# A fused DLRM tower on one core: rests and units of gathered rows turned through two shared PSUM banks, TensorE started with products of the identity, products of each block placed in a reordered program

### What is the reference?

```python
# 512 samples, 26 tables of 1000 to 125000 rows x 128 float32
e = jnp.stack([tbl_0[ids[:, 0]], ..., tbl_25[ids[:, 25]]], axis=1)
combined = jnp.concatenate([dense[:, None, :], e], axis=1)          # 27 features
interactions = jnp.einsum('bfd,bgd->bfg', combined, combined)
iu, ju = jnp.triu_indices(27, k=1)
z = jnp.concatenate([dense, interactions[:, iu, ju]], axis=1)
h = jnp.concatenate([z, dense], axis=1)                             # 607 columns
h = jnp.maximum(h @ W_top1 + b_top1, 0.0)                           # 512
h = jnp.maximum(h @ W_top2 + b_top2, 0.0)                           # 256
y = h @ W_top3
```

### What was edited?

- Rests and units now go through the same two banks of turn_ps in one order (rest, unit, unit of each block), and ScalarE copies both; a turn waits until the turn two before it has been copied. rest_ps is gone.
- gram_ps has two banks for each of its two buffers; the products of a sample still lie 28 wide in tiles of a fixed pitch, now 64 columns instead of 32.
- TensorE begins with 36 transposes of the identity. Hot table 0 comes in two halves with a semaphore each and does not wait for its ids, VectorE makes the first one-hot matrices ahead of the low half, and its memsets run before it waits for the ids.
- ScalarE places rests and units ahead of its copies of the products where it did so behind them. On TensorE layer 1 is cut into parts with turns between them, and layers 2 and 3 of the third tile run behind products(8).
- Of piece 7 ScalarE copies one quarter and VectorE three.

```diff
+WARM = 36
...
+def turn_of(what):
+    return 3 * int(what[1:]) if isinstance(what, str) else 3 * (what // 2) + 1 + what % 2
...
         turn_ps = psum("turn_ps", [P, 2, 512])
-        rest_ps = psum("rest_ps", [P, 512])
-        gram_ps = psum("gram_ps", [P, 2, quads, SLOTS])
+        gram_ps = psum("gram_ps", [P, 2, quads, 2 * SLOTS])
         layer1_ps = psum("layer1_ps", [P, 512])
-        layer2_ps = psum("layer2_ps", [P, 2, 512])
+        layer2_ps = psum("layer2_ps", [P, 512])
...
+        def turned_at(what):
+            return turn_ps[:, turn_of(what) % 2, :]
...
+        half_banks = [layer1_ps[:, :], layer2_ps[:, :], gram_ps[:, 0, quads // 2:, :].rearrange("p q c -> p (q c)")]
...
+        spare = [gram_ps[:, n, h * (quads // 2):h * (quads // 2) + 2, :].rearrange("p q c -> p (q c)")
+                 for n in range(2) for h in range(2)]
+        last_layer1_at = [layer1_ps[:, 0:P], turn_ps[:, 0, 0:P], turn_ps[:, 1, 0:P], spare[3]]
+        last_layer2_at = [spare[1], spare[2]]
+        last_layer3_at = spare[0][0:1, :]
...
-                act.dma_start(table_sb[:, 0, :], hot_tables[:, 0, :]).then_inc(hot_in[0], 16)
-                act.dma_start(dense_rows[:, :, :], dense.rearrange("(t p) d -> p t d", p=P)).then_inc(dense_in, 16)
+                act.dma_start(table_sb[:, 0, 0:half], hot_tables[:, 0, 0:half]).then_inc(hot_in[0], 16)
+                act.dma_start(table_sb[:, 0, half:], hot_tables[:, 0, half:]).then_inc(half_in, 16)
...
-                    act.wait_ge(turned, u + 1)
+                    act.wait_ge(turned, turn_of(u) + 1)
                     act.copy(unit_columns(u), turned_unit(u)).then_inc(placed, 1)
+                def place_rest(n):
+                    if n >= RING:
+                        act.wait_ge(gram_done, n - RING + 1)
+                    act.wait_ge(turned, turn_of(f"r{n}") + 1)
+                    at = ring_at(n)
+                    act.copy(slots[:, first_rest:FEATURES, at:at + BLOCK],
+                             turned_at(f"r{n}")[:, 0:P].rearrange("p (s b) -> p s b", b=BLOCK)).then_inc(placed, 1)
+                def place(what):
+                    if isinstance(what, int):
+                        place_unit(what)
+                    else:
+                        place_rest(int(what[1:]))
...
-                    act.wait_ge(hot_in[n], 32)
+                    act.wait_ge(hot_in[n], 16)
                     if n >= 3:
                         act.wait_ge(one_hot_used, HOT_PARTS * (n - 2))
                     for h in range(2):
                         own = slice(h * half, (h + 1) * half)
                         if n == 0:
+                            if h == 1:
+                                act.wait_ge(half_in, 16)
...
-                    for j in (0, 1):
+                    for j in ((0,) if n == 7 else (0, 1)):
...
                 pairs_of_act(0)
                 place_unit(5)
                 pairs_of_act(1)
+                place_rest(3)
                 place_unit(6)
+                place_unit(7)
                 pairs_of_act(2)
-                place_unit(7)
+                place_rest(4)
                 pairs_of_act(3)
                 place_unit(8)
+                place_unit(9)
                 layer1_relu(0, layer1_at)
-                place_unit(9)
                 pairs_of_act(4)
+                place_rest(5)
+                place_unit(10)
                 layer2_relu(0, layer2_at)
-                place_unit(10)
+                place_unit(11)
                 results(0, layer3_at)
                 layer1_relu(1, layer1_at)
-                place_unit(11)
                 pairs_of_act(5)
+                place_rest(6)
+                place_unit(12)
                 layer2_relu(1, layer2_at)
                 results(1, layer3_at)
-                place_unit(12)
                 place_unit(13)
                 pairs_of_act(6)
+                place_rest(7)
+                place_unit(14)
                 layer1_relu(2, layer1_at)
-                place_unit(14)
+                place_unit(15)
+                pairs_of_act(7)
+                pairs_of_act(8)
                 layer2_relu(2, layer2_at)
                 results(2, layer3_at)
-                pairs_of_act(7)
-                place_unit(15)
-                pairs_of_act(8)
                 layer1_relu(tiles - 1, last_layer1_at)
...
-                def place_rest(n):
-                    if n >= RING:
-                        dve.wait_ge(gram_done, n - RING + 1)
-                    dve.wait_ge(rest_turned, n + 1)
-                    at = ring_at(n)
-                    nc.vector.tensor_copy(slots[:, first_rest:FEATURES, at:at + BLOCK],
-                                          rest_ps[:, 0:P].rearrange("p (s b) -> p s b", b=BLOCK)).then_inc(rest_placed, 1)
...
+                def low_half(n, h):
+                    own = slice(h * half, (h + 1) * half)
+                    at = 2 * n + h
+                    dve.wait_ge(hi_banked, at + 1)
+                    nc.vector.tensor_tensor(table_lo[:, n % 3, own], table_sb[:, n % table_ring, own],
+                                            half_banks[at % 3], ALU.subtract).then_inc(lo_made, 1)
                 for i, (n, c) in enumerate(hot_list):
+                    if n == 0 and c == 4:
+                        low_half(0, 0)
+                    if n == 0 and c == 6:
+                        low_half(0, 1)
                     if c == 0:
-                        dve.wait_ge(hot_in[n], 32)
+                        dve.wait_ge(hot_ids_in[n], 16)
                     if i not in act_share:
                         if i >= ring:
                             dve.wait_ge(one_hot_used, i - ring + 1)
                         nc.vector.tensor_scalar(one_hot[:, i % ring, :], hot_ids_sb[:, n, :], row_ids[:, c:c + 1],
                                                 None, ALU.is_equal).then_inc(one_hot_dve, 1)
-                    if c == 1 and n + 1 < n_hot:
-                        low_part(n + 1)
-                    if c == 4:
-                        for r in rests_of(TURN_EARLY.get(n - 1, ())):
-                            place_rest(r)
+                    if c == (1 if n > 0 else 7) and n + 1 < n_hot:
+                        low_half(n + 1, 0)
+                        low_half(n + 1, 1)
...
-                    for j in (2, 3):
+                    for j in ((1, 2, 3) if n == 7 else (2, 3)):
...
                 pairs_of_dve(7)
+                pairs_of_dve(8)
                 fold(7)
-                pairs_of_dve(8)
                 fold(8)
...
+                def bank_free(what):
+                    if turn_of(what) >= 2:
+                        pe.wait_ge(placed, turn_of(what) - 1)
                 def turn_unit(u):
-                    if u >= 2:
-                        pe.wait_ge(placed, u - 1)
+                    bank_free(u)
                     pe.wait_ge(rows_in[u], 16 * GROUPS)
                     for m in range(GROUPS):
                         out = turned_unit(u)[:, :, m * TOGETHER:(m + 1) * TOGETHER].rearrange("p b s -> p s b")
@@ -480,25 +499,22 @@
                     last.then_inc(turned, 1)
                 def turn_rest(n):
-                    if n >= 1:
-                        pe.wait_ge(rest_placed, n)
+                    bank_free(f"r{n}")
                     pe.wait_ge(rest_in[n], 16)
-                    nc.tensor.transpose(rest_ps[:, 0:P], rest_rows[:, n, :], ident[:, :]).then_inc(rest_turned, 1)
-                def turn(turns):
-                    for at in turns:
-                        if isinstance(at, int):
-                            turn_unit(at)
-                        else:
-                            turn_rest(int(at[1:]))
+                    nc.tensor.transpose(turned_at(f"r{n}")[:, 0:P], rest_rows[:, n, :], ident[:, :]).then_inc(turned, 1)
...
-                    pe.wait_ge(placed, (first + size) // UNIT)
-                    pe.wait_ge(rest_placed, of + 1)
+                    pe.wait_ge(placed, turn_of((first + size) // UNIT - 1) + 1)
...
+                pe.wait_ge(ident_made, 1)
+                for _ in range(WARM):
+                    nc.tensor.transpose(turn_ps[:, 1, 0:P], ident[:, :], ident[:, :])
...
                 turn_unit(6)
                 products(2)
                 turn_unit(7)
+                turn_rest(4)
                 products(3)
-                turn_rest(4)
+                pe.wait_ge(w_dense_summed, 1)
                 turn_unit(8)
-                pe.wait_ge(w_dense_summed, 1)
-                layer1(0)
+                layer1(0, (0, 1))
                 turn_unit(9)
+                layer1(0, (2, 3))
                 products(4)
-                layer2(0, layer2_at)
                 turn_rest(5)
                 turn_unit(10)
+                layer2(0, layer2_at)
+                layer1(1, (0, 1))
+                turn_unit(11)
                 layer3(0, layer3_at)
-                layer1(1)
-                turn_unit(11)
```

(77 more changed lines are left out.)

### What did one profiled run look like?

How to read it: one execution, slowest core, us unless ns; L and a number is a source line. 1 busy time by engine, 2 the same in 40 slices (tenths; PEclk the granted TensorE clock), 3 DMA queues, 4 the chain that set the end, 5 groups by cost and what they waited for, 6 DMA issues and landing times.

```text
span 193.9 us, 3546 instructions
## 1 busy us (share of the span) xinstructions
PE 98.4 (51%) x1468; PEld 76.1 (39%) x1468; DVE 72.9 (38%) x174; ACT 74.3 (38%) x167; POOL 70.9 (37%) x79
## 2 busy tenths in 40 slices
PE   0069968042222000005225999854787766497475
PEld 0048634011111000003112788643787765396374
DVE  0688442131110000020132899399955307420710
ACT  2494625200001022020000995298556337624732
POOL 1778777777777777777700000000000000000000
PEclk9999985555555555555555589997599999999999
DMA  6999669211222221121200000000000000000000
GB/s 181 288 404 391 167 215 408 78 45 54 54 54 54 54 52 48 48 54 54 54 14 0 3 3 0 3 3 3 3 3 3 0 3 0 3 3 2 5 0 0
DMA packets 6534, 13.65 MB, mean 70 GB/s; under 512 B 1907, under 2 KB 2934, under 8 KB 6390
## 3 DMA queue, kind: packets, MB, share of 16 engines
q1 hardware_dynamic: 3254, 7.91, 11.7%
q0 software_dynamic: 2304, 4.72, 8.6%
q10 hardware_dynamic: 960, 0.79, 1.5%
HBM read 13.42 MB, written 0.00 MB: 69 GB/s over the span
## 4 chain that ended last, share of the span: by engine, by line
PE 37%; another core or an unknown queue 34%; DVE 10%; ACT 8%; issue 7%; DMA 3%; SPq 0%; DVEq 0%
PE gram_ps L564 8%; PE gram_ps L566 8%; PE layer_ps L523 6%; PE gram_ps L512 6%; DVE one_hot L406 5%; ACT pairs L312 4%; DMA hot_ids_sb<-in_hot_ids 3%; PE turn_ps L479 2%; DVE table_lo L396 2%; DVE pairs L425 2%; PE layer_ps L518 2%; ACT hidden_t L326 1%; PE layer_ps L542 1%; PE turn_ps L523 1%
## 5 line engine op out<-in xcount | busy, mean ns | idle before, releaser
L564 PE MATMUL gram_ps<-one_hot,table_hi 128*128 128x512 f32 x64 | 34.9, 546 | 72.6 <-issue 45.3
L233 POOL DMA_INDIRECT rows<-in_gathered_tables,row_at x64 | 61.7, 964 | 19.5 <-issue 19.5
L564 PEld LDWEIGHTS gram_ps<-one_hot,table_hi 128*128 128x128 f32 x64 | 15.5, 243 | 86.5 <-issue 59.3
L406 DVE TENSOR_SCALAR one_hot<-hot_ids_sb,row_ids 128x512 fp32r<-128x512 int32 x56 | 24.6, 487 | 40.7 <-remote 34.0
L425 DVE COPY pairs<-gram_ps 27x128 f32<-27x128 f32 (+3 forms) x72 | 24.2, 337 | 25.6 <-PE gram_ps L512 24.7
L566 PE MATMUL gram_ps<-one_hot,table_lo 128*128 128x512 f32 x64 | 31.6, 494 | 0.0
L312 ACT COPY pairs<-gram_ps 27x128 f32<-27x128 f32 (+3 forms) x72 | 23.5, 327 | 10.1 <-PE gram_ps L512 9.3
L262 ACT ACTIVATE one_hot<-distance 128x512 fp32r<-128x512 f32 x8 | 5.0, 631 | 52.4 <-PE gram_ps L566 27.3
L512 PE MATMUL gram_ps<-features_t 128*27 128x28 f32 x1024 | 11.3, 197 | 13.2 <-issue 8.1
L566 PEld LDWEIGHTS gram_ps<-one_hot,table_lo 128*128 128x128 f32 x64 | 16.2, 253 | 2.4
L388 DVE COPY features_t<-rest_ps 128x128 f32<-128x128 f32 x8 | 3.1, 384 | 36.8 <-remote 33.4
(11 more groups left out here) (49 smaller groups left out, 77.8 us busy)
## 6 DMA issues: line engine op xcount, KB each, us to landing
table_sb<-in_hot_tables SPq DMA_DIRECT2D x7, 512.0 KB
hot_ids_sb<-in_hot_ids SPq DMA_DIRECT2D x8, 256.0 KB, 6.4
rows<-in_gathered_tables,row_at POOLq DMA_INDIRECT x64
w_pairs_sb<-in_w_pairs SPq DMA_DIRECT2D x1, 1024.0 KB
table_sb<-in_hot_tables ACTq DMA_DIRECT2D x1, 512.0 KB, 3.8
w_dense_sb<-in_w_dense SPq DMA_DIRECT2D x1, 512.0 KB
w_sb<-in_w SPq DMA_DIRECT2D x1, 512.0 KB
dense_rows<-in_dense ACTq DMA_DIRECT2D x1, 256.0 KB
```

The source lines that it names most:

```text
L233: pool.indirect_dma_start(rows[:, 2 * n + h, m, :], None, gathered_tables, bass.IndirectOffsetOnAxis(ap=row_at[:, n, at:at + 1], axis=0)). ...
L406: nc.vector.tensor_scalar(one_hot[:, i % ring, :], hot_ids_sb[:, n, :], row_ids[:, c:c + 1], None, ALU.is_equal).then_inc(one_hot_dve, 1)
L564: nc.tensor.matmul(hot_bank(n), table_hi[:, n % 3, c * dim:(c + 1) * dim], one_hot[:, i % ring, :], start=(c == 0), stop=False)
```

### What were the times without the change?

| what | value |
| --- | --- |
| median of 3 runs | 196.49 us (196.35 to 197.6) |
| the profiled execution's own time | 195.67 us |
| its span | 193.9 us |
| busy PE / PEld / DVE / ACT / POOL | 98.4 / 76.1 / 72.9 / 74.3 / 70.9 us |
| chain that ended last | PE 37%, "another core or an unknown queue" 34%, DVE 10%, ACT 8%, issue 7%, DMA 3% |
| mean granted clock of TensorE | 0.762 |

### What was expected?

Bounds: TensorE at its lower clock to 17 us, gathers from 30 to 107, TensorE and ScalarE turns from 124. Pieces 2 + 4 + 4.5 less 2 is 8.5, with the start 10, taken as 9.5: 187 us, range 181 to 194.

### What happened to the run time?

Change in run time: -4.2%.

| | before | after |
| --- | --- | --- |
| median of 10 runs each | 197.70 us | 189.13 us |
| ratio, 95% interval | | 0.9576 [0.9528, 0.9624] |
| the profiled execution, and its span | 195.67 us, 193.9 us | 189.78 us, 188.0 us |
| the last gather begins | 96.0 us | 94.9 us |
| piece 0 begins | 124.3 us | 124.7 us |

The change made the kernel 4.2% faster. A second profile of the changed kernel, from an execution of 186.67 us, has a span of 184.9 us: piece 0 begins at 124.0 us, piece 6 comes 39.9 us later, and the end 21.1 us after that.

A forecast was written before the change was run, and what follows sets the result against it.

The forecast's parts named there:

- the order of the pieces: From piece 0 to the end: 2 us at products(3), 4 at layer 1's turns, 4.5 at the end, less 2: 8.5.
- copies and stalls that reappear: Behind piece 0: 2 us taken off the 10.5 us that placements and the end were to save.
- The 1.5 us for the start: First hot tables: higher clock 3 us sooner, split load 1; only parts done when the gathers end count, so 1.5 us.
- The gathers bound everything to 107 us: From 30 to 107 us everything advances one step per 5 us or so while GpSimd issues gathers, ending near 97 us.
- Placements ahead of the copies and between parts of layer 1: ScalarE placing unit 7 ahead of its copies saves 2 us before products(3); layer 1's turns hide three placement waits, 4 us.
- The end: Layers 2 and 3 of tile 2 no longer ahead of products(7); their 4.5 us are filled by copies of pieces 7 and 8.
- Shared banks: ScalarE stalls on shared banks, named in the case for 199 us beside the cost of the 36 transposes; no separate size.
- the rival: 36 transposes in the slow stretch leave nine parts fewer done, 0.85 us each, plus bank stalls: 199 us; slower by over 1%, 0.07.

### Why was the prediction right?

The main cause of the measured gain is the new order of the pieces: the turns and ScalarE's placements stand ahead of the copies and between parts of layer 1, and layers 2 and 3 of the third tile run behind piece 8. With the old order put back and everything else of the change kept, the stretch from the first product to the end took 77.6 us in place of 61.0 to 63.3 (before: 69.6), and the kernel took 2.3% longer than before (ratio 1.0234) instead of 4.2% less. With the 36 products of the identity taken out of both, the stretch took 69.7 us in the old order and 57.9 in the new.

The forecast, 187 us from 196.5 by a sum of 9.5, held (197.70 to 189.13 us, 8.6), in part by luck. Its sum gave the order of the pieces 10.5 us, less 2 for copies and stalls that reappear, 8.5 net; the pieces gave 8.6 in the second profile of the changed kernel (69.6 to 61.0). The order was in fact worth 11 to 12 us, and 2.4 to 3.1 came back. But what took these back were the 36 products of the identity, which had no term behind piece 0, and in the old order the same products took 8 us: that the 2 us came near is luck. The 1.5 us for the start were not seen.

- **The gathers bound everything to 107 us: right.** The forecast held that a head start counts only for the parts of the hot tables done when the gathers end. With 18 of the 72 gathers left out, the last gather began 22.8 us sooner (72.07 for 94.86 us) and piece 0 began 22.8 us sooner (101.96 for 124.74). Whether GpSimd's issuing or the transfers themselves set that end was not tried.
- **Start, 3 us for the higher clock and 1 for the split load, of which 1.5 would count: not seen.** The first part did run at the higher clock (0.40 us a matmul for 0.63), but TensorE then waited 1.94 us ahead of the part at 13.95 us, for something its row does not name. Table 1 began at 18.33 us before, at 15.95 and 16.16 with the new start but without the 36 products, and at 15.1 to 15.8 with them. So the products bought 1 us or less of these 2.5 to 3.2, and the split load and the order of VectorE's work the rest. None of it can be seen at piece 0, which began at 124.7 us for 124.3. The new start put alone into the kernel before gave 125.8 us. In all, piece 0 began at 124.0 to 126.2 us in five profiles with the products and 72 gathers, and at 124.3 to 129.2 in four without, two of which ran the same program of the hot tables and differed by 3.5 us. The scatter is as large as any such effect, so a gain or loss of the start up to piece 0 is not shown.
- **Placements ahead of the copies and between parts of layer 1, 6 us less 2 that come back, 4 net: about right in size, for another reason in the 2.** The three waits of 1.46, 1.46 and 0.99 us ahead of pieces 4, 5 and 6, of which the forecast made 4 us, are gone. From piece 0 to piece 6 before took 41.7 us and the changed kernel 41.0 and 39.9 in its two profiles, although it runs 2.2 us of layer 1 more in that stretch: with these it gained 2.9 and 4.0. With the 36 products taken out the stretch took 36.9 us, a gain of 7.0 counted so. So 3.0 came back in the second profile, and not by ScalarE's copies but with the 36 products.
- **The end, 4.5 us: about right.** From piece 6 to the end 27.9 us became 22.3 and 21.1. Less the 2.2 us of layer 1 that moved ahead of piece 6, that is 3.4 and 4.7. With only the end put back the stretch was 26.4 us, 4.1 and 5.3 longer than in the two profiles. Piece 7 no longer waits behind layers 2 and 3, and the layers fill the time of its copies.
- **The 36 products have a price that the forecast had looked for in the wrong place.** It feared that they would sit in the slow stretch and cost parts there, and put all at 199 us; that did not come. What they did cost came 120 us later: 8 us in the old order (69.7 to 77.6 us with the products as the only difference) and 2.4 to 3.1 in the new. TensorE's program stalls for 1 to 2.5 us at places that are a fixed number of instructions apart, and 36 more products moved these by 36 matmuls: in piece 1 from behind 47 matmuls to behind 11, in piece 2 from behind 39 or 40 to behind 4. One that by that count lay in layer 1, where no profile without the products shows a stall, came to one to three matmuls short of the end of piece 3. There it delays the whole piece and so all its copies (1.9 to 2.4 us), and layer 1 behind it ran at the lower clock (1.6 to 1.7 us for its first eight matmuls on the chain in place of 0.9). In the old order two more such stalls fell on the path, one of 2.5 us inside piece 6 and one inside layer 2 of the second tile (1.8 us). The shift by 36 and the costs are shown; that the stalls at their new places and the lower clock together make up all of the 8 us is read from the profiles, not tried by itself.
- **Shared banks, in the forecast a part of what comes back and of the rival: nothing.** In the old order without the products the pieces took 69.7 us with them and 69.6 without.

Not told apart by any run are the placements, the cutting of layer 1, and the quarter of piece 7 that went from ScalarE to VectorE.

### What carries over to other kernels?

Where a queue of transfers sets the end of a phase, do the transfers' arithmetic first: here a gather less moved the next phase by its 1.25 us, and a head start of 2.5 us ahead of the queue by nothing that could be seen. Order each engine's program so that what the next long piece waits for stands ahead of copies that nobody waits for yet, and let trailing layers fill the time of the last copies; that was worth 11 to 12 us here. And after adding instructions at the head of a long program, look where its stalls fall now: the old order of the pieces took 8 us longer behind 36 more products.

### What did the runs show of the hardware that was not expected?

**TensorE's stalls move with the count of its instructions.** In all four profiles without the products piece 1 stalled behind 47 matmuls, in all six with them behind 11. Where the program has only products and turns, the stalls stand 125 to 128 matmuls apart, each with its weight load, so some 250 instructions. The page counts packets on a queue named "instruction" (q8): 11 of them and 0.18 MB in the profiles without the 36 products, 12 and 0.20 MB with them, 16 to 17 KB each. Their times go with the stalls: in the first profile of the changed kernel four of them moved at 125.7, 129.4, 133.2 and 137.1 us, and TensorE's four waits in that stretch ended at 128.4, 132.1, 135.8 and 139.7 us, each 2.6 to 2.8 us later; in the kernel before, packets at 125.5, 129.4 and 166.9 us stand 2.7 to 2.9 us ahead of the ends of its waits in pieces 1 and 2 and in layer 1 (128.3, 132.3 and 169.7 us). A packet at 142.3 us in the changed kernel, while TensorE ran layer 1, went by without a wait. That fits a program fetched in blocks while it runs, with TensorE waiting when it uses up its instructions faster than the next block becomes ready. The Trainium skill, in the page Runtime: NRT & Kernel Launch, section Terms, says that an engine's instruction memory is "refilled in 16 KiB blocks"; the size of the packets agrees, and that the refill is what TensorE waits for is argued, not shown.

**While GpSimd issued gathers, the other engines went on long after the TensorE work that they wait for.** In the kernel before, the turn of unit 0 was done by 22.8 us and ScalarE had come to its copy at 32.1 us, yet it began it only at 35.0 us:

```profile
22.20 0.60 PE L479 MATMUL turn_ps<-ident,rows 128*128 128x128 f32 x4
...
35.04 0.62 ACT L249 COPY features_t<-turn_ps 128x512 f32<-128x512 f32 x1 [2.91 <-remote]
```

The program has ScalarE wait for nothing but that turn there. From there to the end of the gathers VectorE, ScalarE and TensorE take one step per 5 us or so, four times GpSimd's 1.25 us per gather, behind waits that the trace puts down to "remote" (4.41 and 4.42 us ahead of VectorE's one-hot matrices at 49.76 and 54.66 us). With 18 gathers fewer the stretch was 22.8 us shorter. What delays them is open.
